# Row maxima taken in pairs, evacuations one step later, and the exponential issued ahead of the copy

### What does this kernel compute?

```python
x = x + xattn(ctx, layernorm(x))       # both sides normalised again inside, with gamma and beta
x = x + ffn(layernorm(x))
# xattn: 8 heads of 64. q from x (256 rows); k, v from ctx and from x (256 + 256 = 512 keys);
#        rotary embedding on the keys of ctx
sim  = einsum('bhid,bhjd->bhij', q, k)
attn = softmax(sim, axis=-1)
out  = einsum('bhij,bhjd->bhid', attn, v) @ Wo
# ffn: 8 experts, 256 -> 1024 -> 256, the top 2 of each token, weighted by a softmax of their scores
h = gelu(einsum('td,edp->etp', xf, W1) + b1)
y = einsum('etp,epd->etd', h, W2) + b2
out = einsum('te,etd->td', router_weights, y)
```

### What does the change do?

The maxima of two steps are taken together at even steps. Every unit is evacuated one step after TensorE fills it (R units two steps after, on VectorE). ScalarE issues a step's exponential before the copy of the transposed probabilities of two steps earlier. V2 and V3 are projected in the turn that uses them, at steps 0 and 2. The projections start one step later. The b2 product (GB) of a batch is done a turn later (in the tail, GY does it for the last batch). `choose` is cut in two, the second half (`weigh`) two steps after RS. The start of the loads of two experts' weights in the last turn no longer waits on TensorE and VectorE of the turn before as a whole, and the splits of weights come last in a step.

```diff
-MID_AT = [("R3", 1), ("WO0", 2), ("WO1", 4), ("TX", 5), ("TC", 6), ("Q0", 7), ("R0", 7), ("Q1", 8), ("L0", 8), ("L1", 9),
-          ("X0", 9), ("RX", 10), ("X1", 10), ("R1", 11), ("RS", 11), ("X2", 12), ("X3", 13), ("GT", 14), ("V0", 15),
-          ("R2", 15), ("V1", 16), ("GB", 16), ("V2", 17), ("V3", 17)]
-LS_AT = [MID_AT[0], MID_AT[1], ("LS", 3)] + MID_AT[2:]
-LAST_AT = [("R3", 1), ("WO0", 2), ("LS", 3), ("WO1", 4), ("R0", 7), ("RX", 9), ("R1", 11), ("RS", 12), ("GT", 14), ("R2", 15), ("GB", 16)]
-TAIL_AT = [(u, 0) for u in OUT + ["LS"] + ROUTE + ["LZ"]]
+VALUES = [("V2", 0), ("V3", 2)]
+NEXT = [("TX", 6), ("TC", 7), ("Q0", 8), ("Q1", 9), ("L0", 10), ("L1", 11), ("X0", 12), ("X1", 13), ("X2", 14), ("X3", 15),
+        ("V0", 16), ("V1", 17)]
+SUMS = [("R0", 7), ("R1", 11), ("R2", 15)]
+OUT_AT = [("R3", 1), ("WO0", 4), ("WO1", 5)]
+ROUTE_AT = [("RX", 12), ("RS", 14), ("GT", 17)]
+LATE_ROUTE_AT = [("RX", 10), ("RS", 12), ("GT", 16)]
+LISTED_AT = [("LS", 3), ("GB", 3)]
+MID_AT = in_order(VALUES, LISTED_AT, OUT_AT, NEXT, SUMS, ROUTE_AT)
+LAST_AT = in_order(VALUES, LISTED_AT, OUT_AT, SUMS, LATE_ROUTE_AT)
+TAIL_AT = [(u, 0) for u in ("R3", "LS", "GB", "WO0", "WO1", "RX", "RS", "GT", "GY", "LZ")]
...
             sp.wait_ge(pv_done, STEPS // 2 * (B - 1))
-            for n in range(2):
-                sp.wait_ge(unit_freed[n], last_turn().freed_before(n))
-            sp.wait_ge(kx_lo, IC * B)
             for i, e in enumerate((E - 3, E - 2)):
+                if e == E - 2:
+                    sp.wait_ge(unit_filled, last_turn().nth("V3"))
...
# ScalarE
             def turn(t):
                 for s in range(LAST_STEP):
-                    for e, n in splits_due(t, s):
-                        split_hi(e, n)
+                    if s < STEPS:
+                        hh, q = step_at(s)
+                        act.wait_ge(negmax_ready, STEPS * t.b + s + 1)
+                        nc.scalar.activation(p[:, s % PB], psS[s % SB][:], ACT.Exp, bias=negmax[:, s:s + 1],
+                                             accum_out=rowsum[:, t.parity, q, hh:hh + 1]).then_inc(exp_done, 1)
                     if 2 <= s < STEPS + 2:
...
                         nc.scalar.activation(pT[:, j % 2, r], psT[:], ACT.Copy).then_inc(pt_ready, 1)
-                    if s < STEPS:
-                        hh, q = step_at(s)
-                        act.wait_ge(negmax_ready, STEPS * t.b + s + 1)
-                        nc.scalar.activation(p[:, s % PB], psS[s % SB][:], ACT.Exp, bias=negmax[:, s:s + 1],
-                                             accum_out=rowsum[:, t.parity, q, hh:hh + 1]).then_inc(exp_done, 1)
-
-                    for u in [u for u in t.due(s - 1) if u[0] == "X"] + [u for u in t.due(s) if u[0] != "X"]:
+                    if t.has_prev and s == t.at["RS"] + 2:
+                        exp_gap(t)
+
+                    for u in [u for u in t.due(s - 2) if u[0] == "X"] + [u for u in t.due(s - 1) if u[0] != "X"]:
                         evacuate(t, u)
-                        if u == "RS":
-                            exp_gap(t)
+                    for e, n in splits_due(t, s):
+                        split_hi(e, n)
...
# VectorE
-                    if s < STEPS:
-                        dve.wait_ge(s_filled, STEPS * t.b + s + 1)
-                        V.tensor_reduce(negmax[:, s:s + 1], psS[s % SB][:], AX.X, ALU.max,
-                                        negate=True).then_inc(negmax_ready, 1)
-                    for e, n in splits_due(t, s):
-                        split_lo(e, n)
-                    if t.has_next and s == 2:
+                    if s < STEPS and s % 2 == 0:
+                        for i in (s, s + 1):
+                            dve.wait_ge(s_filled, STEPS * t.b + i + 1)
+                            V.tensor_reduce(negmax[:, i:i + 1], psS[i % SB][:], AX.X, ALU.max,
+                                            negate=True).then_inc(negmax_ready, 1)
+                    if t.has_next and s == 1:
                         stats_in(t.b + 1)
                     if t.has_next and s == 4:
                         xhat_in(t.b + 1, nth_in)
-                    if s >= 5 and (s - 5) % 4 == 0:
-                        invert_sums(t, (s - 5) // 4)
-                    for u in t.due(s):
+                    for u in [u for u in t.due(s - 2) if u in ("R0", "R1", "R2", "R3")]:
                         evacuate(t, u)
-                    if t.has_prev and s == 5:
+                    for u in [u for u in t.due(s - 1) if u not in ("R0", "R1", "R2", "R3")]:
+                        evacuate(t, u)
+                    if s >= 6 and (s - 6) % 4 == 0:
+                        invert_sums(t, (s - 6) // 4)
+                    if t.has_prev and s == 7:
...
-                    if t.has_prev and s == 7:
+                    if t.has_prev and s == 9:
                         xn_route(t.b - 1, nth_route)
+                    if t.has_prev and s == t.at["RS"] + 2:
+                        weigh(t)
+                    for e, n in splits_due(t, s):
+                        split_lo(e, n)
...
# TensorE
                         if s == 0:
-                            for n in range(2):
-                                pe.wait_ge(unit_freed[n], t.freed_before(n, 1))
+                            for u in ("L0", "L1"):
+                                evacuated(t.previous(), u)
                             pe.wait_ge(kx_lo, IC * (t.b + 1))
...
                         if j == 0:
-                            for n in range(2):
-                                pe.wait_ge(unit_freed[n], t.freed_before(n))
+                            evacuated(t.previous(), "V0")
+                            evacuated(t.previous(), "V1")
+                            evacuated(t, "V2")
+                            evacuated(t, "V3")
```

More of the change, by code:

```diff
@@ L46, with in_order @@
 PROJ = ["TX", "TC", "Q0", "Q1", "L0", "L1", "X0", "X1", "X2", "X3", "V0", "V1", "V2", "V3"]
[L47 to L51, removed]
-MID_AT = [("R3", 1), ("WO0", 2), ("WO1", 4), ("TX", 5), ("TC", 6), ("Q0", 7), ("R0", 7), ("Q1", 8), ("L0", 8), ("L1", 9),
-          ("X0", 9), ("RX", 10), ("X1", 10), ("R1", 11), ("RS", 11), ("X2", 12), ("X3", 13), ("GT", 14), ("V0", 15),
-          ("R2", 15), ("V1", 16), ("GB", 16), ("V2", 17), ("V3", 17)]
-LS_AT = [MID_AT[0], MID_AT[1], ("LS", 3)] + MID_AT[2:]
-LAST_AT = [("R3", 1), ("WO0", 2), ("LS", 3), ("WO1", 4), ("R0", 7), ("RX", 9), ("R1", 11), ("RS", 12), ("GT", 14), ("R2", 15), ("GB", 16)]
-START_AT = [(u, 0) for u in PROJ]
-TAIL_AT = [(u, 0) for u in OUT + ["LS"] + ROUTE + ["LZ"]]
+VALUES = [("V2", 0), ("V3", 2)]
[6 more added lines that the diff above has]
+LISTED_AT = [("LS", 3), ("GB", 3)]
+def in_order(*plans):
+    return sorted(sum(plans, []), key=lambda unit: unit[1])
+START_AT = [(u, 0) for u in PROJ if u not in ("V2", "V3")]
+FIRST_AT = in_order(VALUES, NEXT, SUMS)
+SECOND_AT = in_order(VALUES, OUT_AT, NEXT, SUMS, ROUTE_AT)
+MID_AT = in_order(VALUES, LISTED_AT, OUT_AT, NEXT, SUMS, ROUTE_AT)
+LAST_AT = in_order(VALUES, LISTED_AT, OUT_AT, SUMS, LATE_ROUTE_AT)
+TAIL_AT = [(u, 0) for u in ("R3", "LS", "GB", "WO0", "WO1", "RX", "RS", "GT", "GY", "LZ")]
 SB = 3
@@ L98, in due, with previous @@
         return [u for u in self.units if self.at[u] == s]
+    def previous(self):
+        return turn_of(self.b - 1)
 def turn_of(b):
-    plans = [START_AT, FIRST_AT, MID_AT] + [LS_AT] * (B - 3) + [LAST_AT, TAIL_AT]
+    plans = [START_AT, FIRST_AT, SECOND_AT] + [MID_AT] * (B - 3) + [LAST_AT, TAIL_AT]
     return Turn(b, plans[b + 1], sum(len(plan) for plan in plans[:b + 1]), b < B - 1, b > 0)
@@ L123, in start_turn, with values_of @@
     return turn_of(-1)
+def values_of(t, u):
+    return t.parity if u in ("V2", "V3") else 1 - t.parity
 def xlo_before(t):
@@ L500, in norm_in, with split_x @@
                 G.tensor_tensor(rstd[:, 2:4], rstd[:, 2:4], rt[:], ALU.mult).then_inc(rstd_ready, 1)
[L502 to L507, removed]
+            def split_x(nth, n):
+                i = 1 - n
+                pool.drain()
+                pool.wait_ge(x32_ready, nth + n)
+                G.tensor_tensor(xT[:, 1, i], x32, xT[:, 0, i], ALU.subtract).then_inc(xlo_ready, 1)
             def split_kx(b, parity):
@@ L526, in _ @@
             norm_in(1)
-            split_x(1)
+            split_x(1, 0)
+            split_x(1, 1)
             split_kx(0, 0)
             norm_in(2)
-            split_x(3)
+            split_x(3, 0)
+            split_x(3, 1)
             split_kx(1, 1)
@@ L535, in _ @@
                     norm_in(2 * t.b + 1)
-                    split_x(2 * t.b + 3)
+                    split_x(2 * t.b + 3, 0)
                     norm_route(2 * t.b + 2)
+                    split_x(2 * t.b + 3, 1)
                     split_kx(t.b + 1, 1 - t.parity)
@@ L605, in evacuate @@
                 elif u[0] == "V":
-                    last = nc.scalar.activation(v[nxt][:, int(u[1]), :], bank[:], ACT.Copy, scale=1.0 / (SX * SW))
```

(44 more changed lines are left out.)

### What does the profiler show before the change?

How to read it: one execution, slowest core, us unless ns; L and a number is a source line. 1 busy time by engine, 2 the same in 40 slices (tenths; PEclk the granted TensorE clock), 3 DMA queues, 4 the chain that set the end, 5 groups by cost and what they waited for, 6 DMA issues and landing times.

```text
span 797.3 us, 18293 instructions
## 1 busy us (share of the span) xinstructions
PE 637.4 (80%) x6327; PEld 489.8 (61%) x6328; DVE 481.3 (60%) x1171; ACT 416.5 (52%) x1028; POOL 149.7 (19%) x204
## 2 busy tenths in 40 slices
PE   1969878798698788788788786453999999999960
PEld 1547556366366456456456454343999999999950
DVE  4456467366566566566665668744766666666635
ACT  3376565365364374464465477401656555555536
POOL 2120121020020020021011000002333333333320
PEclk9999999799999999999999999665999999999995
DMA  8311010002001002002002072100111111111118
GB/s 287 121 32 49 1 64 5 0 2 67 2 1 67 1 1 68 1 2 67 1 1 67 28 258 73 53 14 28 40 46 53 39 53 46 46 53 41 51 34 316
DMA packets 28421, 43.39 MB, mean 54 GB/s; under 512 B 3832, under 2 KB 21056, under 8 KB 28352
## 3 DMA queue, kind: packets, MB, share of 16 engines
q1 hardware_dynamic: 23168, 31.69, 12.0%
q0 software_dynamic: 3840, 10.49, 4.1%
q10 hardware_dynamic: 1360, 0.53, 0.2%
HBM read 33.40 MB, written 9.44 MB: 54 GB/s over the span
## 4 chain that ended last, share of the span: by engine, by line
issue 57%; PE 27%; POOLq 9%; DMA 2%; ACT 2%; DVE 2%; DVEq 0%; SPq 0%; POOL 0%; ACTq 0%
PE psO L1230 13%; PE psS L1218 10%; PE psT L1218 3%; POOLq L512 3%; POOLq L488 2%; ACT weights L718 2%; POOLq L505 1%; PE proj L1206 1%; POOLq L518 1%; DMA yrows<-early,yids 1%; POOLq L491 1%; DMA tables<-in_tables 1%; DMA weights<-yrows 0%; POOLq L486 0%; DMA early<-xrows,wcol 0%
## 5 line engine op out<-in xcount | busy, mean ns | idle before, releaser
L1061 PE MATMUL proj<-weights 128*128 128x256 f16 (+1 forms) x960 | 149.3, 309 | 38.5 <-ACT early L606 10.2
L645 ACT ACTIVATE early<-psS,negmax 128x512 f32<-128x512 f32 x128 | 87.9, 687 | 119.0 <-DVE negmax L893 118.9
L1061 PEld LDWEIGHTS proj<-weights 128*128 128x128 f16 x960 | 93.3, 101 | 79.0 <-issue 15.8
L1230 PE MATMUL psO<-weights,early 128*128 x936 | 108.6, 273 | 0.4 <-DVE early L1030 0.4
L641 ACT ACTIVATE early<-psT 128x512 f32<-128x512 f32 x128 | 76.3, 596 | 60.4 <-PE psT L1164 58.1
L893 DVE TENSOR_REDUCE negmax<-psS 128x1 f32<-128x512 f32 x128 | 85.8, 680 | 34.7 <-PE psS L1155 34.7
L1164 PE MATMUL psT<-tables,early 128*128 128x128 f32 x512 | 82.6, 285 | 22.6 <-ACT early L641 22.6
L1230 PEld LDWEIGHTS psO<-weights,early 128*128 128x128 f16 x936 | 88.1, 98 | 11.3 <-issue 0.9
L1164 PEld LDWEIGHTS psT<-tables,early 128*128 128x128 f32 x512 | 57.6, 143 | 55.0 <-issue 46.8
L693 ACT ACTIVATE early<-psS,b1cur 128x128 f32<-128x128 f32 x236 | 67.2, 369 | 39.5 <-PE psS L1218 39.4
L1218 PE MATMUL psS<-early 128*128 128x128 f16 x1416 | 87.1, 221 | 0.0
(11 more groups left out here) (158 smaller groups left out, 902.8 us busy)
## 6 DMA issues: line engine op xcount, KB each, us to landing
stage<-in_W SPq DMA_DIRECT2D x24, 512.0 KB, 4.0
weights<-in_W SPq DMA_DIRECT2D x4, 1024.0 KB, 6.8
weights<-yrows SPq DMA_DIRECT2D x8, 512.0 KB, 6.9
xrows<-xhl SPq DMA_DIRECT2D x8, 256.0 KB, 2.3
out<-x_all SPq DMA_DIRECT2D x8, 256.0 KB, 3.5
x_all<-in_x SPq DMA_DIRECT2D x1, 1792.0 KB, 10.3
weights<-in_ctx SPq DMA_DIRECT2D x1, 1792.0 KB, 14.8
weights<-in_Wkv SPq DMA_DIRECT2D x2, 512.0 KB, 6.4
```

The source lines that it names most:

```text
L645: nc.scalar.activation(p[:, s % PB], psS[s % SB][:], ACT.Exp, bias=negmax[:, s:s + 1], accum_out=rowsum[:, t.parity, q, hh:hh + 1]).then_i ...
L1061: last = mm(out, left[:, a, c], right[:, b, c], start=(n == 0 and c == 0), stop=(n == 2 and c == KC - 1))
L1230: last = mm(psY[i], hs[i][:, xs, c, :], weights[:, bass.ds(base + (ws * FC + c) * D, D)], start=(n == 0 and c == 0), stop=(n == 2 and c == ...
```

### How long did it take before?

| | |
|---|---|
| time, median of 3 runs | 797.51 us (796.48 to 800.06) |
| time of the profiled execution, and its span | 799.13 us, 797.3 us |
| busy over the span: TensorE, VectorE, ScalarE, GpSimd | 80%, 60%, 52%, 19% |
| mean granted TensorE clock | 0.939 of full speed |
| attention turns (scores of the first begin at 38.4 us, of the last step of the last at 493.2 us) | about 62 us for each of the inner ones |

### What happened to the run time?

The edit cost 7.2% of the run time.

| kernel | median | ratio to before, 95% interval |
|---|---|---|
| before | 798.78 us (4 runs, 796.48 to 800.21) | |
| changed | 856.1 us (4 runs, 852.12 to 859.09) | 1.0717 (1.0664 to 1.0771) |

The change makes the kernel 57 us slower. The profiled execution took 852.12 us, with a span of 850.3 us.

The account below looks back on a forecast made before the run. An inner turn was taken as set by TensorE's work plus 10.5 us of waiting. Savings of 5 us a turn (30 over six inner turns), 2.5 first and 2 last sum to 34.5 off 797.5: 763 us, range 742 to 786.

Parts of the forecast that it names:

- TensorE is the busiest engine of a turn and stands 10.5 us of it; the waits come from order: Inner turn: no engine is full; TensorE works 51.89 of 62.40 us and waits 10.5 us because of order.
- ScalarE's 17.1 us of waits for maxima come from VectorE sitting in units not yet filled, and go when maxima come first: Inner turn: ScalarE waited 17.1 us though scores were there; VectorE sat in unfilled units, 3.77 us for Q0.
- VectorE and ScalarE evacuate what is already filled, so waiting falls by about 4 us a turn: Inner turns: evacuating only filled units was among the changes expected to remove about 4 of TensorE's 10.5 us of waiting.
- The waits at TX and TC, which were to stay: Inner turns: waits at TX and TC, whose evacuations are long, were expected to remain; no size given.
- TensorE keeps its 51.9 us, and about 1 us of slow matmuls goes: Inner turns: no arithmetic is removed, TensorE's work stays 51.9 us, and about 1 us of slow matmuls goes.
- V1's 3.16 us wait at the turn's end and its half-speed matmuls go: Turn's end: V1 waited 3.16 us for a bank, then its matmuls took 2.74 us against V0's 1.46, losing 1.3 us.
- The first turn gives 2.5 us, the last 2 us: First turn, waiting 9 of 51.00 us, gives 2.5 us; last, waiting 14 of 54.00 us, nets 2 us despite V2, V3.
- The adverse way: a late maximum holds back the copy, 2 us a turn: Late maximum delays copy and TensorE; with bank waits, 2 us a turn beyond gains means about 810 us; slower overall: 0.11.

### Why was the prediction wrong?

The forecast was 763 us, 34.5 us faster, in a range of 742 to 786 us. Measured: 856.1 us, 57 us slower, ratio 1.0717 (1.0664 to 1.0771).

**The main cause is the evacuation of units one step after TensorE fills them.** With that alone undone in the changed kernel it took 819.1 us, 37 us less; added alone to the kernel before, it made 909.6 us out of 798.5 us. The second cause is the exponential ahead of the copy: undone alone it gave 843.2 us (13 us less), added alone to the kernel before 843.3 us (45 us more). With both undone the kernel took 797.5 us, ratio 0.9986 (0.9963 to 1.0008) to the kernel before. The two overlap: apart they give back 50 us, together 58.6 us (856.1 less 797.5).

The rest of the change (pairs of maxima, V2 and V3 in the turn that uses them, new places of the units, weight splits at the end of a step, an earlier start of two loads) is worth nothing measurable in sum, but it isn't without effect. With both parts undone the last turn began 18.0 us earlier than before and its scores took 12.3 us longer (44.1 us, before 31.8). And it softens the two parts: one step later cost 111 us in the kernel before, with its plan of the units, and 46 us in the new one (843.2 with the copy first, less 797.5; the R units are two steps later there, one in the other), the exponential first 45 us in the kernel before and 22 us in the new plan with evacuation as before (819.1 less 797.5).

The longest wait of ScalarE for a maximum in an inner turn of the kernel before bears on two of the points below:

```profile
329.32 0.69 ACT L645 ACTIVATE early<-psS,negmax 128x512 f32<-128x512 f32 x1 [4.50 <-DVE negmax L893]
```

VectorE sat in no unfilled unit there. It was at work from 324.6 to 328.7 us, finding places for GT, and took the maximum right after; V1's fill, which waited 3.16 us for its bank, began at 330.65.

Point by point:

- *TensorE is the busiest engine of a turn and stands 10.5 us of it; the waits come from order.* The count held (51.89 of 62.40 us).
- *ScalarE's 17.1 us of waits for maxima come from VectorE sitting in units not yet filled, and go when maxima come first.* Only in part: VectorE's own work stood in front of the longest of them (4.50 us, above). In the changed kernel VectorE waits 11.2 us of the inner turn for scores that aren't there (3.8 before), and inside units it still waits for ScalarE, 10.2 us (10.5 before). ScalarE's waits rose to 22.6 us: the scores came later, and the 4 us of finding places, which the new plan puts at the turn's end, now stand ahead of the turn's first maximum. VectorE began that maximum 2.8 us after its scores were there, and ScalarE waited 5.85 us for it.
- *VectorE and ScalarE evacuate what is already filled, so waiting falls by about 4 us a turn.* **This is the step that failed.** It looked at the two evacuating engines and not at TensorE, which comes back for the bank. There are two banks in turn, so TensorE needs a bank again two units later, and in steps with two units one step later. A unit evacuated a step later is freed only behind the next step's scores, maximum, exponential and copy: the fill of Q0, a projection of the next batch, stood 2.08 us for the bank of TC, the unit two fills earlier, at the end of a chain whose scores TensorE had begun 4.5 us before. With the later evacuation alone undone, the waits for the banks of X and TX fell from 15.4 to 7.1 us and from 11.2 to 2.7 us. The waits at TX and TC, which were to stay, grew: TensorE's wait for TX's bank from 4.1 to 11.2 us in all, and that for TC's bank (8.9 us) was new. From the second turn to the last scores TensorE's idle time rose from 72.0 to 93.7 us. Without the two causes the six inner turns took 360.7 us, before 371.5: the rest of the change gave 1.8 us a turn, where the forecast had 5.
- *TensorE keeps its 51.9 us, and about 1 us of slow matmuls goes.* It became 58.1 us in the inner turn, and 29.9 us more from the second turn to the last scores, for nearly the same instructions. Pauses of 1 to 2 us come several times a turn. By an estimate from the mean clocks, 0.97 in a turn of 62.4 us is about 4 us at half clock (twice 0.03 of it), and 0.86 in 72.2 us is about 20 us. The sum had 1 us a turn of slow matmuls going; more slow matmuls came instead, and the 29.9 us are over half of the 57.
- *V1's 3.16 us wait at the turn's end and its half-speed matmuls go.* This held: V1's six matmuls took 1.46 us in the changed kernel and no wait stands before them. But the pause had stood behind VectorE's finding of places, and moved with it: 1.64 and 1.00 us at the next turn's start, with V3 at 2.77 us for six matmuls.
- *The first turn gives 2.5 us, the last 2 us.* The first took 3.0 us more (51.9 us, now 54.9, from its first scores to the next turn's), though it began 2.9 us earlier; with both parts undone it took 47.7 us. The last one's scores took 31.8 us before and 45.5 us after, at a clock of 1.00 and 0.88. The forecast read 14 us of waiting from a window (446 to 500 us) that begins 16 us before the last turn; in its own 31.8 us TensorE stood only 7.2 us. And its loss is hardly due to the two causes, as the 44.1 us with both undone show: it comes with the rest of the change. There V2 and V3 took 4.2 us of TensorE, and VectorE waited 7.6 us for ScalarE's half of the weight splits (0.3 us before). Neither was tested alone.
- *The adverse way: a late maximum holds back the copy, 2 us a turn.* The mechanism exists and costs 13 us here, 22 us with the evacuation as before. It was rightly described, but it is the smaller of the two causes. Waits for banks were named beside it, without what would lengthen them, and the two were sized together at 2 us a turn more than is won; the inner turn's median rose by 7.1 us (61.3 to 68.4).

### What carries over to other kernels?

An evacuation has two ends: before it is put later so that its engine never waits, count when the producer comes back for the buffer, and what then lies in that engine's order ahead of the evacuation. With two buffers in rotation and two fills in some steps, "one step later" puts a whole step's chain (scores, maximum, exponential, copy) into the producer's path. In the new plan, which has mostly one fill a step among its other changes, it cost 46 us instead of 111 us; a third buffer was not tried. Where TensorE is the limit, price a new pause with the clock that follows it. And try each part of a bundled reorder alone, and look at the stages apart: here one part carried most of the loss and a second the rest, while the other parts together looked worthless only because a gain in the inner turns and a loss in the last one cancelled.

### What did the runs show of the hardware?

The granted clock fell to its half level (1.2 of 2.4 GHz) after shorter pauses than the one that stood before it in the kernel before. There V1's six slow matmuls (2.74 us) followed an idle time of 3.16 us; in the changed kernel pauses of 1.64 and 1.00 us, with one short group of transposes between them, were followed by scores that took 1.46 us instead of 0.82, at a granted clock of 0.50, and by this fill of V3:

```profile
298.56 2.77 PE L1093 MATMUL proj<-weights 128*128 128x512 f16 x6
```

Six matmuls of this shape took 1.46 us at full clock. One pause of about 2 us didn't always bring the clock down: in the kernel before, 24 matmuls behind an idle time of 2.10 us took 2.79 us, as long as the 24 before them without a pause. By run, the mean granted clock over the span was 0.939 before, 0.929 with both parts undone, 0.921 with the later evacuation undone, 0.912 with the order undone, 0.901 changed, and 0.876 with the later evacuation alone in the kernel before. The Trainium skill ("TensorE: Matmul & The Clock Gate", section "A second HAM failure mode: psum-queue depth-cycling") says that frequent small idles of TensorE between groups of matmuls make its clock swing between the two levels; the trace agrees, with 0.97 falling to 0.86 in an inner turn whose pauses before the projections were each about 2 us at most.
